# Eight key slots, earlier query loads, an earlier bias and maximum rows issued by ScalarE in an attention between two feed-forward layers

## The chip, the cores and the metric

One core of one Trainium2 chip. The metric is the device time of one execution in microseconds. The engines are called PE (TensorE), ScalarE (ACT), VectorE (DVE), POOL (GpSimd) and SP (SyncE, which only issues transfers here).

## The reference

```python
x = x + 0.5 * ffn(layernorm(x))          # 2048 x 256 -> 2048 hidden -> 256, gate/up/down from packed 4-bit codes
x = x + attn(layernorm(x))               # 16 heads of 16, 2048 positions, causal softmax, q/k/v/o with biases
x = x + 0.5 * ffn(layernorm(x))          # the same weights again
```

All arithmetic of the reference is float32. The causal attention is `softmax(q k^T / 4 + mask) v`, followed by `o @ Wo.T + bo`.

## The kernel before

The 2048 positions are four blocks of 512. The kernel runs the first feed-forward layer over the four blocks, with the weight decoding, the projections to queries, keys and values, and some early row maxima threaded into it. The projected queries and keys are split into three bf16 parts each and written to DRAM with 96 rows per head; they are loaded back in groups.

**Steps.** The attention runs over 160 steps. A *group* is four heads of one block of 512 queries (16 groups, `groups`), and a *step* is one group with one block of 128 keys. Steps 0 to 47 (groups 0 to 7) serve the query blocks 0 and 1. Then the second feed-forward layer runs over blocks 0 and 1; then steps 48 to 159 (groups 8 to 15) serve blocks 2 and 3, and the feed-forward layer over these ends the kernel. Groups begin at steps 0, 4, 8, 16, 24, 28, 32, 40 and 48, 60, 76, 88, 104, 116, 132, 144. The last four steps of a group are masked: their scores, exponentials and weighing cover 512, 384, 256 and 128 columns.

In a step PE makes four scores (`score`, L857), one a head, ScalarE takes their exponentials (L1339; in the tails, when no maxima are left, two in one instruction, L1344), POOL masks the diagonal tiles (`mask_prob`, L677), and PE weighs the values (`weigh`, L946, eight matmuls), one step behind. Scores go through three PSUM banks, so score *n* waits for exponential *n* - 3.

**Row maxima.** The exponentials need the row maximum ahead of time, and the score matmul subtracts it with three additional rows: the queries' tile has three rows with the maximum in three bf16 parts, the keys' tile has three *constant rows* of -1. So each group's maxima are computed some groups ahead: PE makes a score tile of 128 queries by up to 512 keys (`maxima`, L881 and L885), VectorE reduces it (L1553; L1556 where the tile is masked), POOL splits the maximum into three parts (`split_max`, L662 to L669), PE turns it (`turn_max`, L896), ScalarE copies it to `max_rows` (`copy_max`, L1270), and SP transfers it into the queries' tile (`max_row`, L540). There are 640 maximum tiles: 67 within the first feed-forward layer, 125 in steps 4 to 36, 127 within the second layer's first half, 321 in steps 50 to 137. They go through three PSUM banks of their own.

**What sets the order.** `max_steps` gives each maximum its step: the first one that the quota allows (`quota`, `late_quota`), but not before the step in which its key slot and its query slot come free plus two. `turn_at` is the step in which a group's maxima are turned and copied: two steps behind its last maximum. Before the change these are steps 1, 14, 18, 22, 30, 38 for groups 2 to 7 and steps 49, 72, 80, 101, 110, 131, 139 for groups 9 to 15; groups 0, 1 and 8 are turned within feed-forward layers.

**Loads.** Queries have four slots (`queries`), so a group's queries are loaded when the group four before it is done. Keys and values come in 24 loads of four heads by 512 keys (`loads`, `load_keys`: one transfer of keys, L531, and two of values, L535) into six slots (`key_slot`), each freed in the step that `keys_free` gives. SP issues all transfers in program order: behind the last projections it waits in `outs_landed` until every row has landed in DRAM, loads Wo and bo, and then runs `step_loads(d)`, which for each step issues the maximum rows turned in it, then the queries and keys whose slot that step frees. Each of them waits on SP for its own condition.

POOL runs in step order too: `add_bias` (L686) adds the output bias to the residual, one block in each of the steps 20 to 23, ahead of that step's masks.

The lines of `copy_max` on ScalarE:

```python
nc.scalar.activation(max_rows[:, g % 2, :], psum[0:NHQ * NPART * SUB, turn_bank(g), 0:P], ACT.Copy).then_inc(s["x_free"], 1)
act.wait_ge(s["x_free"], turn_use[g] + 1)
act.sem_inc(s["max_rows"], 1)
```

Of the kernel before, what the change touches and what calls it, by code (L numbers as in the profile page):

```python
# [43 lines left out]
KSLOTS = 6  # L44
# [8 lines left out]
def build_program(nc, h, Wq, bq, Wk, bk, Wv, bv, Wo, bo, gW, gS, uW, uS, dW, dS, out):  # L53
# [6 lines left out]
    with outer:  # L60
# [67 lines left out]
        def program(s, t):  # L128
# [48 lines left out]
            def key_slot(r):  # L177
                return (0, 1, 2, 3, 4, 5, 0, 2)[r] if r < N_LOADS_H else (1, 3, 4, 0, 5, 2)[(r - N_LOADS_H) % KSLOTS]

# [3 lines left out]
            def keys_free(r):  # L183

                before = loads_before(r)
                if not before:
                    return 0 if r < 4 else 7
# [23 lines left out]
            EARLY = 3  # L211

# [39 lines left out]
            def late_quota(d):  # L252
                whole, first = NHQ * len(chunks) - LATE, 2 * 32 - (N_MID - 112)
                return (d - 49) * first // 16 if d < 66 else first + (d - 65) * (whole - first) // 72

            def max_steps():

                at = [-2] * N_EARLY
                for n in range(N_EARLY, NHQ * len(chunks)):
# [9 lines left out]
                    ready = [keys_free(r) + 2] if r >= 4 else []  # L269
                    ready += [queries_free(g) + 2] if g >= QSLOTS else []  # L270
                    at.append(max([d, at[-1]] + ready))
# [110 lines left out]
            with ExitStack() as st:  # L382
# [61 lines left out]
                xt_even = tb("xt_even", [P, 2, PL, BT], F32R)  # L444
                xt_odd = tb("xt_odd", [P, 2, PL, BT], F32R)
# [17 lines left out]
                def keys(r):  # L463

                    slot = key_slot(r)
                    return (k_early, k_more, k_late)[slot // 2][:, slot % 2]
# [4 lines left out]
                with nc.Block() as block:  # L471
                    @block.sync
                    def _(sp):
# [68 lines left out]

                        def constant_rows(r):
# [38 lines left out]
                        for g in turned(1):  # L582
                            max_row(g)
# [9 lines left out]
                        constant_rows(5)  # L593
                        load_keys(4)
# [3 lines left out]
                        outs_landed(NB - 1)  # L598
# [3 lines left out]

                        def step_loads(d):
                            if d > 1:
                                for g in turned(d):
                                    max_row(g)
                            for g in range(QSLOTS, NG_A):
# [15 lines left out]
                        for d in range(1, SPLIT + 1):  # L623
                            step_loads(d)
                        store(0)
                        for g in MID_TURNS.values():
                            max_row(g)
                        store(1)
# [7 lines left out]
                    def _(pool):  # L636
# [54 lines left out]
                        for first, end in HALVES:  # L691
# [4 lines left out]
                            for d in range(first, end):  # L696
                                if 20 <= d < 20 + NB:
                                    add_bias(d - 20)
# [8 lines left out]
                    def _(pe):  # L707
# [127 lines left out]
                        def score(d, j):  # L835
# [4 lines left out]
                            if kb == 0 and j == 0:  # L840
# [3 lines left out]
                                if g == 4:  # L844
                                    pe.wait_ge(s["ones"], 96)
# [1006 lines left out]
```

## Time and profile before

| | |
|---|---|
| median of 3 runs | 1065.89 us (1065.36 to 1067.67) |
| the profiled execution | 1067.03 us, span 1065.3 us |
| PE busy | 1017.7 us (96%) |
| VectorE, ScalarE, POOL busy | 696.6, 553.5, 97.2 us |
| first attention stretch (steps 0 to 47) | about 342 to 480 us |
| second attention stretch (steps 48 to 159) | about 647 to 922 us |
| mean granted clock of PE | 0.992 of 2.4 GHz |

The rows below come from views of one execution. In a timeline row stand the start in us, the duration in us, the engine, line and operation, what it writes and reads with the shapes, how many instructions are merged (x4), and in brackets how long the engine had been idle before and what ended that. PEld is PE's loading of weights, which runs beside its matmuls. SPq is SP's queue of transfers; its duration is that of the issue, not of the movement. The durations of matmuls of which several run side by side overlap. A busy PE is not a PE at its peak.

### The profile page before, as it was taken

The page shows a single profiled execution, that of the slowest core. Times are in us where ns is not written, and L with a number is a line of the kernel's source. Part 1 is how long each engine was busy: PE and PEld are TensorE (multiplying, and loading weights), DVE is VectorE, ACT ScalarE, POOL GpSimd, SP SyncE. Part 2 cuts the span into 40 slices and gives each one's busy share as a digit, 9 for nine tenths or more (in the row PEclk, how much of TensorE's full clock was granted, in tenths as well). Part 3 has the DMA queues.
Part 4 walks back from the last instruction along what each step waited for, and adds up shares of the span by engine and source line. Part 5 has one row for each costly group of instructions (what it writes and reads, how often), then busy time and mean ns, then how long its engine had stood idle before and what let it go on. Part 6 is the DMA issues. An engine that isn't in the chain of part 4 may idle for free.

```text
span 1065.3 us, 23388 instructions
## 1 busy us (share of the span) xinstructions
PE 1017.7 (96%) x9514; PEld 702.5 (66%) x9514; DVE 696.6 (65%) x1605; ACT 553.5 (52%) x1008; POOL 97.2 (9%) x337
## 2 busy tenths in 40 slices
PE   5999999999999788989999999999999999999998
PEld 4888888887887444348877774344444434588887
DVE  7986545557547668845778875879889861443333
ACT  6754442442443667763322226877887877633232
POOL 0000000000001326320000000111011111100000
PEclk9999999999999989999999999999999999999999
DMA  7010043043031453121000000111120100000000
GB/s 205 2 28 8 7 133 71 7 133 71 1 87 52 105 142 85 48 68 35 1 1 21 1 1 22 36 43 37 43 72 3 42 3 2 2 1 1 20 1 20
DMA packets 85181, 44.18 MB, mean 41 GB/s; under 512 B 47954, under 2 KB 85074, under 8 KB 85074
## 3 DMA queue, kind: packets, MB, share of 16 engines
q1 hardware_dynamic: 85074, 42.69, 15.3%
q8 instruction: 75, 1.23, 0.5%
q14 instruction: 32, 0.26, 0.1%
HBM read 25.63 MB, written 16.78 MB: 40 GB/s over the span
## 4 chain that ended last, share of the span: by engine, by line
PE 83%; DVE 7%; ACT 3%; issue 2%; DMA 2%; POOL 1%; SPq 0%; ACTq 0%; POOLq 0%; DVEq 0%
PE psum L1016 17%; PE psum L763 15%; PE psum L857 10%; PE psum L946 9%; PE psum L1035 8%; PE psum L778 8%; PE psum L885 6%; PE psum L881 3%; DVE attn_part_max L1553 2%; PE psum L810 2%; ACT attn_prob L1344 2%; PE psum L991 1%; PE psum L822 1%; PE psum L123 1%; PE psum L958 1%
## 5 line engine op out<-in xcount | busy, mean ns | idle before, releaser
L1339 ACT ACTIVATE attn_prob<-psum 128x512 f32<-128x512 f32 (+3 forms) x508 | 237.0, 545 | 79.9 <-PE psum L857 78.1
L1553 DVE TENSOR_REDUCE attn_part_max<-psum 128x1 f32<-128x512 f32 x384 | 241.5, 684 | 36.7 <-PE psum L885 18.6
L763 PE MATMUL psum<-ffn_xt,all_w_hi 128*128 128x512 f32 x512 | 167.8, 409 | 0.0
L946 PE MATMUL psum<-attn_prob,attn_vals 128*32 128x512 f32 (+3 forms) x1280 | 148.8, 539 | 6.7 <-POOL attn_prob L677 6.2
L1556 DVE CUSTOM_DVE_ANT_0 attn_junk<-psum,attn_mask 128x128 bf16<-128x128 f32 (+3 forms) x256 | 116.0, 488 | 48.1 <-PE psum L885 31.1
L1380 ACT ACTIVATE ffn_act_out<-psum 128x512 f32<-128x512 f32 x64 | 38.3, 598 | 144.8 <-PE psum L1016 144.1
L1035 PE MATMUL psum<-all_w_hi,ffn_inner 128*128 128x256 f32 x512 | 103.8, 287 | 0.2
L763 PEld LDWEIGHTS psum<-ffn_xt,all_w_hi 128*128 128x128 f32 x512 | 91.8, 190 | 17.2
L778 PE MATMUL psum<-all_w_hi,ffn_inner 128*128 128x256 f32 x512 | 101.5, 282 | 0.3 <-DVE all_x L1504 0.2
L763 PE MATMUL psum<-ffn_xt,all_w_lo 128*128 128x512 f32 x256 | 101.6, 397 | 0.0
L677 POOL TENSOR_SCALAR_AFFINE_SELECT attn_prob<-attn_prob 128x128 f32<-128x128 f32 x256 | 71.8, 298 | 241.2 <-ACT attn_prob L1339 180.3
L1217 ACT ACTIVATE ffn_act_out<-psum 128x512 f32<-128x512 f32 x64 | 38.2, 597 | 100.5 <-PE psum L763 100.2
L1492 DVE TENSOR_TENSOR ffn_inner<-ffn_act_out,ffn_inner 128x512 fp32r<-128x512 f32 x64 | 44.1, 689 | 65.8 <-ACT ffn_inner L1223 65.6
L1016 PE MATMUL psum<-ffn_xt_odd,all_w_hi 128*128 128x512 f32 x256 | 86.0, 417 | 0.0
L778 PEld LDWEIGHTS psum<-all_w_hi,ffn_inner 128*128 128x128 f32 x512 | 82.6, 188 | 3.5 <-issue 1.0
L1016 PE MATMUL psum<-ffn_xt_even,all_w_hi 128*128 128x512 f32 x256 | 84.3, 411 | 0.2 <-DVE ffn_xt_even L1650 0.2
L1035 PEld LDWEIGHTS psum<-all_w_hi,ffn_inner 128*128 128x128 f32 x512 | 82.7, 189 | 2.2 <-DVE ffn_inner L1655 0.6
L1660 DVE TENSOR_TENSOR ffn_act_out<-ffn_act_out,psum 128x512 f32<-128x512 f32 x64 | 43.8, 684 | 60.6 <-ACT ffn_act_out L1380 60.2
L1386 ACT ACTIVATE ffn_inner<-ffn_act_out 128x512 fp32r<-128x512 f32 x64 | 40.4, 631 | 63.9 <-PE psum L1035 53.9
L778 PE MATMUL psum<-all_w_lo,ffn_inner 128*128 128x256 f32 x256 | 71.5, 279 | 0.0
L1035 PE MATMUL psum<-all_w_lo,ffn_inner 128*128 128x256 f32 x256 | 71.5, 279 | 0.0
L1497 DVE TENSOR_TENSOR ffn_act_out<-ffn_act_out,psum 128x512 f32<-128x512 f32 x64 | 43.8, 684 | 33.0 <-ACT ffn_act_out L1217 32.4
(162 smaller groups left out, 1657.3 us busy)
## 6 DMA issues: line engine op xcount, KB each, us to landing
qk_rows<-qkv_parts SPq DMA_DIRECT2D x16, 384.0 KB, 2.6
qk_rows<-qkv_parts SPq DMA_DIRECT2D x16, 256.0 KB, 3.0
attn_k_early<-qk_rows SPq DMA_DIRECT2D x9, 384.0 KB, 3.6
attn_q_early<-qk_rows SPq DMA_DIRECT2D x8, 384.0 KB, 3.9
attn_vals<-v_rows SPq DMA_DIRECT2D x48, 64.0 KB, 3.8
attn_q_more<-qk_rows SPq DMA_DIRECT2D x8, 384.0 KB, 3.6
attn_k_more<-qk_rows SPq DMA_DIRECT2D x8, 384.0 KB, 4.6
attn_k_late<-qk_rows SPq DMA_DIRECT2D x7, 384.0 KB, 3.5
```

What stands on the lines that cost most here:

```text
L677: nc.gpsimd.affine_select(out=tile, in_=tile, compare_op=ALU.is_ge, fill=0.0, base=0, pattern=[[1, P]], channel_multiplier=-1).then_inc(s[ ...
L763: last = nc.tensor.matmul(psum[:, 2 * m + q % 2, :], w_part[a][:, 3 * g + m, pl, o:o + P], xt[:, b % 2, c, pl, :], start=(n == 0), stop=(n ...
L778: last = nc.tensor.matmul(psum[:, ACC + i // 2, (i % 2) * H:(i % 2 + 1) * H], inner[:, a, q % 2, i * P:(i + 1) * P], w_part[e][:, 3 * (c / ...
L857: last = nc.tensor.matmul(psum[r:r + 32, score_bank(n), at:BT], keys(key_load(g, c))[part, j, o * P + r:o * P + r + 32], queries(g)[part, ...
L885: last = nc.tensor.matmul(psum[k:k + 32, max_bank(n), 0:cols], queries(g)[0:KR, hd, i * P + k:i * P + k + 32], keys(r)[0:KR, hd, 0:cols], ...
L946: last = nc.tensor.matmul(psum[32 * hd:32 * hd + 32, O0, at:BT], vals[:, key_slot(r) * SUB + kb % SUB, VALUES_AT[hd]:VALUES_AT[hd] + 32], ...
L1016: last = nc.tensor.matmul(psum[:, 2 * m + q % 2, :], w_part[a][:, 3 * g + m, pl, o:o + P], xt2[b % 2][:, c, pl, :], start=(n == 0), stop=( ...
L1035: last = nc.tensor.matmul(psum[:, ACC + i // 2, (i % 2) * H:(i % 2 + 1) * H], inner2[:, a, q % 2, i * P:(i + 1) * P], w_part[e][:, 3 * (c ...
L1339: nc.scalar.activation(prob[:, n % PRING, at:BT], psum[:, score_bank(n), at:BT], ACT.Exp).then_inc(s["exp"], 1)
L1492: nc.vector.tensor_tensor(inner[:, 1, k % 2, :], act_out[:, k % 2, :], as_f32(inner[:, 0, k % 2, :]), ALU.subtract).then_inc(s["inner_lo"], 1)
L1553: nc.vector.tensor_reduce(to, psum[:, bank, :], AX.X, ALU.max).then_inc(s["max_read"], 1)
L1556: nc.vector.tensor_tensor_reduce(out=junk[:, hd % 2, 0:cols], in0=psum[:, bank, 0:cols], in1=mask[:, BT - cols:BT], scale=1.0, scalar=STAR ...
```

## The change

- `KSLOTS` is 8 instead of 6. The two new slots lie in `k_last`, a tile in the memory of `xt_odd`, and in a longer `vals`. `key_slot` is one table of 24 entries: loads 14 and 15 use slots 7 and 6, later loads are redistributed. `last_keys` on SP waits until the gate and up products of the second layer's first half are done, then issues the constant rows and the loads 14 and 15. PE waits for these rows at group 10.
- `max_steps`: the late quota is one straight line over 90 steps from step 48 on; no step from 48 on takes more than four maxima; a maximum's distance from the step that frees its slot is two steps in the first stretch and three in the second, and none for what was free by step 48. The turns of groups 10 to 13 move from steps 72, 80, 101, 110 to 68, 77, 99, 108; the others stay.
- The queries of groups 4 and 5 are issued by `first_queries`, the first behind the constant rows of loads 4 and 5, the second behind the last projected rows; `outs_landed` moves behind the loads of step 18.
- `add_bias` runs in steps 16 to 19.
- The transfer of the maximum rows moves from SP to ScalarE's queue, behind `copy_max`, for every turn within the attention (13 of 16).

```diff
-KSLOTS = 6
+KSLOTS = 8
...
-                return (0, 1, 2, 3, 4, 5, 0, 2)[r] if r < N_LOADS_H else (1, 3, 4, 0, 5, 2)[(r - N_LOADS_H) % KSLOTS]
+                return (0, 1, 2, 3, 4, 5, 0, 2, 1, 3, 4, 0, 5, 2, 7, 6, 1, 3, 4, 0, 5, 2, 7, 1)[r]
...
-                    return 0 if r < 4 else 7
+                    return 0 if r < 4 else 7 if r < N_LOADS_H else SPLIT + 1
...
+            STEP_MAX, DELAY = 4, (2, 3)
...
-                whole, first = NHQ * len(chunks) - LATE, 2 * 32 - (N_MID - 112)
-                return (d - 49) * first // 16 if d < 66 else first + (d - 65) * (whole - first) // 72
+                return (d - SPLIT + 1) * (NHQ * len(chunks) - LATE) // 90
...
-                    ready = [keys_free(r) + 2] if r >= 4 else []
-                    ready += [queries_free(g) + 2] if g >= QSLOTS else []
-                    at.append(max([d, at[-1]] + ready))
+                    ready = [free + DELAY[d >= SPLIT] for free in (keys_free(r), queries_free(g)) if free and not free <= SPLIT <= d]
+                    d = max([d, at[-1]] + ready)
+                    at.append(d + 1 if at[-STEP_MAX:] == [d] * STEP_MAX and n >= LATE else d)
...
+                with ExitStack() as st_keys:
+                    k_last = tensors(st_keys, "attn")("k_last", [P, 2, NHQ, BT], BF16)
                 xt_odd = tb("xt_odd", [P, 2, PL, BT], F32R)
...
+                        def first_queries(g):
+                            sp.wait_ge(s["weighted"], queries_free(g))
+                            load_queries(g)
...
                         outs_of(2)
-                        for g in turned(1):
-                            max_row(g)
...
                         constant_rows(4)
                         constant_rows(5)
+                        first_queries(QSLOTS)
                         load_keys(4)
                         load_keys(5)
                         for n in (2, 3):
                             out_part(NU * (NB - 1) + n)
-                        outs_landed(NB - 1)
+                        first_queries(QSLOTS + 1)
                         sp.wait_ge(s["xt_turned"], len(NORMS))
...
+                        def last_keys():
+                            sp.wait_ge(t["gu"], 2 * NQ)
+                            for r in range(N_LOADS_H + 6, N_LOADS_H + 8):
+                                constant_rows(r)
+                                load_keys(r)
+
                         def step_loads(d):
-                            if d > 1:
-                                for g in turned(d):
-                                    max_row(g)
-                            for g in range(QSLOTS, NG_A):
+                            for g in range(QSLOTS + 2, NG_A):
...
                             step_loads(d)
+                            if d == 18:
+                                outs_landed(NB - 1)
                         store(0)
                         for g in MID_TURNS.values():
                             max_row(g)
+                        last_keys()
                         store(1)
...
-                                if 20 <= d < 20 + NB:
-                                    add_bias(d - 20)
+                                if 16 <= d < 16 + NB:
+                                    add_bias(d - 16)
...
+                                if g == NG_H + 2:
+                                    pe.wait_ge(s["ones"], 128)
...
                             act.sem_inc(s["max_rows"], 1)
+                            if turn_at[g] > 0:
+                                nc.scalar.dma_start(queries(g)[KR:KR + NPART, :, :].rearrange("r a (i t) -> r (a i) t", t=P),
+                                                    max_rows[:, g % 2, :]).then_inc(s[f"max_in{g % 4}"], 16)
```

## Rows read from the trace of the kernel before

**Rows 1.** Busy time by stretch: length, engines, PE clock, DMA share, GB/s

```profile
740.00:760.00 20.00, 19.78 (x324) 8.62 (x320) 19.46 (x35) 15.06 (x35) 4.19 (x15) 1.00 0.08 23
...
980.00:1000.00 20.00, 20.00 (x117) 17.48 (x116) 6.72 (x11) 5.51 (x9) 0.00 (x0) 1.00 0.00 0
```

**Rows 2.** Timeline, steps 8 to 15; the 376.46 row is the chain's

```profile
376.46 0.29 PE psum L946 x8
...
381.98 0.94 SPq L524 DMA_DIRECT2D attn_q_early<-qk_rows  x2
...
384.76 1.57 ACT L1339 ACTIVATE attn_prob<-psum 128x512 f32<-128x512 f32 x3 [0.44 <-PE psum L857]
...
388.80 0.10 PEld L885 LDWEIGHTS psum<-attn_k_late,attn_q_early 96*32 96x32 bf16 x4 [3.78 <-DMA attn_q_early<-qk_rows]
...
390.52 1.82 ACT L1339 ACTIVATE attn_prob<-psum 128x384 f32<-128x384 f32 x4 [0.61 <-PE psum L857]
393.92 0.38 ACT L1339 ACTIVATE attn_prob<-psum 128x256 f32<-128x256 f32 x1 [1.58 <-PE psum L857]
...
396.11 0.92 ACT L1339 ACTIVATE attn_prob<-psum 128x128 f32<-128x128 f32 x4 [0.60 <-PE psum L857]
```

**Rows 3.** Busy time by stretch, behind the two waits for loads

```profile
390.10:393.40 3.30, 3.30 (x44) 1.46 (x40) 1.47 (x8) 1.77 (x4) 2.01 (x9) 0.50 0.67 157
...
693.90:697.30 3.40, 3.40 (x44) 1.34 (x40) 1.18 (x8) 1.54 (x3) 0.00 (x0) 0.50 0.00 0
```

**Rows 4.** Steps 20 to 24: POOL's timeline, the chain, busy time by stretch

```profile
408.52 0.29 POOL L677 TENSOR_SCALAR_AFFINE_SELECT attn_prob<-attn_prob 128x128 f32<-128x128 f32 x1 [5.05 <-ACT attn_prob L1339]
...
411.38 2.33 POOL all_x L686
...
415.60:418.50 2.90, 1.74 (x44) 0.96 (x39) 2.52 (x5) 1.03 (x4) 2.90 (x6) 1.00 0.00 0
418.50:421.30 2.80, 1.86 (x40) 0.95 (x28) 2.05 (x5) 2.06 (x4) 2.80 (x6) 1.00 0.00 0
421.30:424.40 3.10, 2.90 (x56) 1.74 (x60) 1.87 (x13) 2.13 (x5) 2.13 (x9) 1.00 0.41 128
```

**Rows 5.** Timeline, steps 65 and 66, where key load 14 is first read

```profile
688.95 1.03 SPq L535 DMA_DIRECT2D attn_vals<-v_rows  x2
...
691.44 1.09 ACT L1339 ACTIVATE attn_prob<-psum 128x512 f32<-128x512 f32 x2 [0.54 <-PE psum L857]
693.52 0.13 PEld L885 LDWEIGHTS psum<-attn_k_early,attn_q_more 96*32 96x32 bf16 x4 [2.47 <-issue]
...
696.85 2.07 ACT L1339 ACTIVATE attn_prob<-psum 128x512 f32<-128x512 f32 x4 [1.70 <-PE psum L857]
```

**Rows 6.** ScalarE's timeline; the issues of maximum rows (ns: least, median, most)

```profile
658.60 2.06 ACT L1339 ACTIVATE attn_prob<-psum 128x512 f32<-128x512 f32 x4 [0.39 <-PE psum L857]
...
710.02 0.26 ACT L1270 ACTIVATE attn_max_rows<-psum 48x128 bf16<-48x128 f32 x1
710.40 1.57 ACT L1339 ACTIVATE attn_prob<-psum 128x512 f32<-128x512 f32 x3
...
733.49 2.06 ACT L1339 ACTIVATE attn_prob<-psum 128x512 f32<-128x512 f32 x4 [0.55 <-PE psum L857]
...
876.14 2.85 ACT L1344 ACTIVATE attn_prob<-psum 128x1024 f32<-128x1024 f32 x3 [0.17 <-ACT attn_max_rows L1270]
...
L540 SPq DMA_DIRECT2D attn_q_early<-attn_max_rows x8: 705/728/786, 257.0 to 803.1; - x8
```

**Rows 7.** Timeline, steps 131 and 132

```profile
854.46 0.73 SPq L540 DMA_DIRECT2D attn_q_more<-attn_max_rows  x1
...
856.68 0.10 PEld L857 LDWEIGHTS psum<-attn_q_more,attn_k_early 99*32 99x32 bf16 x4 [1.24 <-DMA attn_q_more<-attn_max_rows]
```

**Rows 8.** VectorE's timeline, unmasked maxima back to back

```profile
741.29 6.07 DVE L1553 TENSOR_REDUCE attn_part_max<-psum 128x1 f32<-128x512 f32 x10 [0.30 <-PE psum L885]
```

**Rows 9.** Timeline, step 48

```profile
649.32 1.11 PE L857 MATMUL psum<-attn_q_early,attn_k_early 99*32 99x512 bf16 x8 [1.61 <-ACT attn_prob L1339]
```

More of the change, by code:

```diff
@@ L465, in keys @@
                     slot = key_slot(r)
-                    return (k_early, k_more, k_late)[slot // 2][:, slot % 2]
+                    return (k_early, k_more, k_late, k_last)[slot // 2][:, slot % 2]
                 def rows(w):
@@ L1819, in build_program @@
                   "part_out0 part_out1 v_out0 v_out1 v_out2 v_out3 ")
-        A_SEMS = ("q_in0 q_in1 q_in2 q_in3 kv_in0 kv_in1 kv_in2 kv_in3 kv_in4 kv_in5 max_in0 max_in1 max_in2 max_in3 made ones scored exp masked weighted "
+        A_SEMS = ("q_in0 q_in1 q_in2 q_in3 kv_in0 kv_in1 kv_in2 kv_in3 kv_in4 kv_in5 kv_in6 kv_in7 max_in0 max_in1 max_in2 max_in3 made ones scored exp masked weighted "
                   "biased o_copied max_scored max_read x_full x_free row_max max_step max_parts max_rows rden ")
```

## The prediction

> **What bounds it now.** I read the page's shares first (the table above): PE is busy 96% of the span, so only time that PE spends waiting, or at half clock, can be had. Then the busy time by stretch [rows 1]: a feed-forward stage (980 to 1000 us) runs PE without a gap, while the attention over steps 0 to 47 (342 to 480 us) and 48 to 159 (647 to 922 us) shares the time between PE, ScalarE and VectorE. The edits touch these two stretches alone. There a step of four full exponentials takes ScalarE 2.06 us; steps with three row-maximum scores start 2.46 us apart, ScalarE waiting 0.39 us for PE, and steps with four start 2.61 us apart, with 0.55 us of wait [rows 6]. PE is the pace there; one more maximum costs a step 0.15 us. VectorE reads full maxima at 0.61 us each (ten in 6.07 us) [rows 8], so four take 2.43 us: in the masked steps at a group's end, where scores, exponentials and weighing are short, VectorE is the pace. A repair on PE's side can be worth less than the wait that it removes, because VectorE comes next.
>
> **Early query loads.** SP issues the last rows of keys, waits until they have landed, loads Wo and bo, and only then loads the queries of groups 4 and 5, at 381.98 us; PE's first maximum of group 4 waits 3.78 us for them, until 388.80 us [rows 2]. Behind that stall the clock is at 1.2 GHz (0.50 granted) with PE fully busy, after 3.3 us without work [rows 3]. ScalarE's starts size the whole: 5.76 us from step 12 to 13 and 3.40 us from 13 to 14 [rows 2], against 2.46 us for such a step undisturbed and 2.19 us for the masked step behind it (393.92 to 396.11): 4.5 us. After the change group 4's queries go out behind the constant rows, about 369 us, some 15 us before their use. The queries of group 5 wait for step 7's weighing, which ends at 376.75 us [rows 2]; Wo and bo are queued behind that wait and still start sooner than now. The wait for landed rows moves behind step 18, ahead of the first load that reads the last block (step 20). Late next is VectorE, which has four full maxima in steps 15 and 16; so I take 4.2 us. Ends: 3.3 us (PE's bare idle time, the clock falling anyway) and 4.5 us.
>
> **Bias at steps 16 to 19.** Four additions of 2.33 us each stand in POOL's queue; now at least three lie between masks of steps 20 to 23, on the chain [rows 4]. POOL was idle 5.05 us before the mask at 408.52 us [rows 4], and the additions need only bo and the last normalisation, so they fit behind the masks of step 15 (four times 2.33 plus 1.1 us for splitting group 4's maxima is 10.4 us, and some 11 us lie there); one that is late costs only what it overhangs. But VectorE is busy 2.52 of 2.90, 2.05 of 2.80 and 1.87 of 3.10 us in the three stretches held up [rows 4]: idle 2.36 us, all that an earlier mask can give before VectorE binds. I take 2.0 us; ends 1.1 us (VectorE's first two gaps) and 2.4 us (all three).
>
> **Eight key slots.** Key load 14 shares slot 1 with load 8, is free at step 64 and is read at step 66. Its last values are issued at 688.95 us and PE's maximum starts at 693.52 us, after 2.47 us of idle weight loading [rows 5]; the half clock follows again [rows 3]. From step 65 to 66 it is 5.41 us [rows 5] instead of 2.46: 2.9 us (ends 2.0, the gap less the half microsecond that weight loading idles in such a step anyway, and 3.0). With slots 6 and 7, loads 14 and 15 are issued while the first feed-forward pair ends, 13 and 21 steps before use; the least distance of the later loads grows from 3 steps to 11, so no later load takes this wait's place. The price is eight DMAs ahead of an output store on SP (two new ones of constant rows, and six moved: keys, and values at 1.03 us a load [rows 5]), some 4 us from about 642 us, beside matmuls: nothing; if the cover went, only a store would be late, and the first key load that follows it on SP is due at step 64. PE's new wait for the constant rows is at step 76, long after.
>
> **Maxima spread over 90 steps, at most four each.** Seven of the 321 maxima move to steps 48 and 49, which have none. Worked out from the planner: unmasked steps 50 to 137 have 38 fours in place of 42 (0.6 us), and masked group ends 12 in place of 15. Going by VectorE's 0.61 us, three ends gain about 0.6 us and the one at steps 56 to 59 loses 0.8 us: 0.9 us net. Against that, steps 48 and 49 begin after PE has idled 1.61 us behind the first exponential [rows 9] and run partly at half clock, which is free now because PE has nothing more to do: with seven maxima about 1.0 us. Sum: a gain of 0.5 us; ends a loss of 1.5 us (all seven in a slow clock) and a gain of 2.0 us.
>
> **Transfers issued by ScalarE.** This is the expensive part. SP takes 0.72 us to issue one such transfer [rows 6]; no row shows ScalarE issuing one. Thirteen turns move (all but groups 0, 1 and 8). Each stands after the first exponential of its step; ScalarE already waits there for its own copy, and copy and wait take 0.38 us [rows 6]. That uses up what it has to wait for PE anyway (0.39 us, or 0.55 us with four maxima). If the issue holds ScalarE as long as SP, it holds up the three exponentials behind it, and PE's score banks with them. Five turns (steps 18, 68, 77, 99, 108) lie in unmasked steps: 0.38 + 0.72 less 0.39 or 0.55 is 0.71 or 0.55 us, 0.64 us each, 3.2 us. Step 139 is in the tail, where ScalarE runs without a pause [rows 6]: 0.7. Step 38: 0.3, step 49 (slow clock): 0.4. Steps 14, 22 and 30 have short exponentials under VectorE's pace: 0.5 together. Step 1 lies under a chain of normalisation, and at step 131 PE waits for the transfer itself: 0. Sum 5.1 us lost. Ends: 0 (issued beside running exponentials) and 13 times 0.84 us (the issue, and again the 0.12 us from the copy's end to the next exponential [rows 6]), 10.9 us. A gain is nearly excluded: SP issued its transfer 0.07 us after the copy ended (854.39), and PE waited 1.24 us for the landing at step 132 [rows 7]; that stays. What SP is spared gives nothing, as its loads then have 11 steps to spare.
>
> The Trainium skill (DMA: Bandwidth & Descriptors, Issuing engines are not separate DMA queues) says that spreading issue over engines saves only sequencer time; by it this part brings nothing, as SP's time is not short here. Its Perfetto Trace Analysis (Per-instruction lifecycle) has a compute instruction leave the sequencer for a wait queue, but a DMA hold it until the descriptors are made. By that the loss is 13 times the issue less ScalarE's slack, and the end at 0 falls away.
>
> **Sum.** 4.2 + 2.0 + 2.9 + 0.5 = 9.6 us gained, 5.1 lost: 4.5 us less. The profiled execution took 1067.03 us (span 1065.3), so 1062.5 by it; it lies 1.14 us above the median of the runs, 1065.89, and against the median I give 1061.4 us.
>
> **Rivals.** (1) The issue costs ScalarE nothing in the way: 9.6 us gained, 1056.3 us. For it: ScalarE is busy 15.06 of 20 us [rows 1]. Against: its wait in the turn's own step is used up already. Chance 0.18. (2) Only the bare waits go: the clock still falls nearby, and VectorE takes what POOL gives. Then 3.3 + 2.0 + 0 + 0 = 5.3 us gained against 5.1: 1065.7 us. For it: VectorE's 19.46 of 20 us [rows 1]. Against: both falls of the clock [rows 3] came right behind a wait that the change takes away. Chance 0.20. (3) Slower: ScalarE's issue, 0.84 us at each of the 13 turns with nothing hidden, 10.9 us, against gains at their low ends and no gain from the spreading (3.3 + 1.1 + 2.0 = 6.4): 1070.4 us. It decides from 0.49 us a turn with those gains, from 0.74 us with all 9.6. Chance 0.09. That the edits don't do what they say: the loads might still be late on SP; the plan leaves over ten steps, so this is in (2). My forecast has 0.53.
>
> **Numbers.** The bounds all at once would give 1054.0 to 1071.9 us; for 8 in 10 I take 1056.0 (rival 1 and a little) to 1066.6 (rival 2 and a little). About 0.2%, 2.1 us, is what a measurement of this kernel can tell. Faster by more: 0.50 of the forecast's 0.53, rival 1 whole and 0.03 of rival 2, 0.71. Within: 0.03 and 0.17, 0.20. Slower: rival 3, 0.09.
>
> **What would show it.** Early loads: no wait of PE for query rows near 385 us, full clock at 390. Slots: no gap at key load 14, near step 62. Bias: four additions back to back before step 20's masks, VectorE without gaps in steps 20 to 25. ScalarE: an issue row of about 0.7 us after each copy of a maximum row, and the following step starting 3.1 to 3.2 us after its own in unmasked steps. I am wrong if those steps keep 2.5 to 2.6 us (rival 1), if VectorE is full while the span is unchanged (rival 2), or if masked and early turns show the 0.8 us too (rival 3).

## The result, and the profile after

| | before | after |
|---|---|---|
| median | 1065.99 us (4 runs, 1065.36 to 1067.67) | 1054.22 us (4 runs, 1053.63 to 1055.21) |
| profiled execution | 1067.03 us | 1054.76 us |
| its span, mean granted clock | 1065.3 us, 0.992 | 1053.0 us, 0.998 |

The ratio is 0.9888 [0.9871, 0.9905]: 11.8 us less, where 4.5 less was forecast. It lies 1.8 us below the low end of the range.

I first cut both spans at the start of the weighings of steps 0 and 48 and at the end of those of steps 47 and 159, which are plain in PE's timeline. In us:

| stage | before | after | difference |
|---|---|---|---|
| first feed-forward, to step 0's weighing | 345.10 | 342.47 | -2.6 |
| steps 0 to 47 | 134.85 | 129.12 | -5.7 |
| second feed-forward, first half | 171.73 | 171.21 | -0.5 |
| steps 48 to 159 | 270.08 | 268.75 | -1.3 |
| second feed-forward, second half | 143.55 | 141.47 | -2.1 |

5.2 us of the 12.3 come from stages in which the change edits next to nothing. That was not in my sum at all, and the experiments had to find it.

**Where the named waits went.** PE's weight loading in the kernel after, the first two maxima that read group 4's queries: the first waits for nothing, where 3.78 us stood in [rows 2], and the second for VectorE.

```profile
382.88 0.11 PEld L898 LDWEIGHTS psum<-attn_k_late,attn_q_early 96*32 96x32 bf16 x4
...
383.53 0.10 PEld L898 LDWEIGHTS psum<-attn_k_late,attn_q_early 96*32 96x32 bf16 x4 [0.27 <-DVE attn_part_max L1572]
```

SP's timeline of the kernel after: group 4's queries go out at 366.00 us and group 5's at 375.00 us, ahead of Wo; before, both went at 381.98 us [rows 2].

```profile
366.00 0.43 SPq L526 DMA_DIRECT2D attn_q_early<-qk_rows  x1
...
375.00 0.86 SPq L526 DMA_DIRECT2D attn_q_early<-qk_rows  x1
375.91 0.62 SPq L605 DMA_DIRECT2D proj_raw_o<-in_L_attn_Wo  x1
```

Busy time by stretch, kernel after (columns as in [rows 1]): behind group 4's first maxima the clock is full [rows 3 had 0.50], and VectorE is busy in every moment from 404 to 413 us, where steps 20 to 23 run, as the step on the bias said [rows 4 had it idle]. The last row is steps 65 and 66, where the clock was at 0.50 behind the wait for key load 14 [rows 3].

```profile
390.10:393.40 3.30, 3.24 (x68) 1.62 (x68) 3.27 (x14) 2.35 (x6) 3.14 (x5) 1.00 0.00 0
404.00:407.00 3.00, 3.00 (x62) 1.47 (x57) 3.00 (x6) 1.80 (x5) 2.11 (x9) 1.00 0.56 152
407.00:410.00 3.00, 2.98 (x61) 1.08 (x50) 3.00 (x6) 1.94 (x8) 1.55 (x6) 1.00 0.22 35
410.00:413.00 3.00, 2.79 (x54) 1.40 (x56) 3.00 (x7) 1.97 (x5) 1.26 (x6) 1.00 0.03 5
682.50:688.50 6.00, 6.00 (x96) 2.38 (x92) 5.54 (x13) 4.61 (x9) 0.83 (x4) 1.00 0.30 64
```

POOL's timeline of the kernel after shows three of the additions back to back (the fourth stands ahead of them), over before step 20's first mask, and VectorE's shows sixteen maxima in one row.

```profile
394.24 7.06 POOL L697 TENSOR_TENSOR all_x<-all_x,proj_bias_o 128x1024 f32<-128x1024 f32 x3
402.37 0.29 POOL L688 TENSOR_SCALAR_AFFINE_SELECT attn_prob<-attn_prob 128x128 f32<-128x128 f32 x1 [1.07 <-ACT attn_prob L1355]
```

```profile
404.03 9.65 DVE L1569 TENSOR_REDUCE attn_part_max<-psum 128x1 f32<-128x512 f32 x16
```

SP issues the keys of loads 14 and 15 by 636.37 us; PE's first load of weights from `k_last`, the tile of the two new slots, is at 673.4 us, so they have 37 us to land (the second line is a summary by tile: least, median, most ns, first and last start).

```profile
636.37 0.43 SPq L533 DMA_DIRECT2D attn_k_last<-qk_rows  x1
```

```profile
L898 PEld LDWEIGHTS psum<-attn_k_last,attn_q_more x320: 92/97/99, 673.4 to 848.4; 96*32 96x32 bf16 x160
```

ScalarE's timeline of the kernel after, steps 67 to 69, then the turn of step 139. The issue holds ScalarE: after the copy comes 0.75 us of issue, and the next exponential starts 0.91 us after the copy's end, where 0.12 us lay between them before [rows 6]. The step started 2.60 us after its predecessor (688.53 less 685.93) as always; the next starts at 691.64 us, 3.11 us later. The bracket puts the 0.91 us down to PE's score; that the issue makes the gap is shown by `a_sp` (experiment 5), which has the same turn without the issue and without the gap.

```profile
685.93 2.06 ACT L1355 ACTIVATE attn_prob<-psum 128x512 f32<-128x512 f32 x4 [0.39 <-PE psum L870]
688.53 0.60 ACT L1355 ACTIVATE attn_prob<-psum 128x512 f32<-128x512 f32 x1 [0.54 <-PE psum L870]
689.03 0.26 ACT L1283 ACTIVATE attn_max_rows<-psum 48x128 bf16<-48x128 f32 x1
689.39 0.75 ACTq L1288 DMA_DIRECT2D attn_q_more<-attn_max_rows  x1
690.20 3.54 ACT L1355 ACTIVATE attn_prob<-psum 128x512 f32<-128x512 f32 x7 [0.91 <-PE psum L870]
...
864.71 0.26 ACT L1283 ACTIVATE attn_max_rows<-psum 48x128 bf16<-48x128 f32 x1
865.07 0.76 ACTq L1288 DMA_DIRECT2D attn_q_more<-attn_max_rows  x1
865.93 2.86 ACT L1360 ACTIVATE attn_prob<-psum 128x1024 f32<-128x1024 f32 x3 [0.97 <-PE psum L870]
```

The Trainium skill (Perfetto Trace Analysis, Per-instruction lifecycle) has a DMA hold the issuing sequencer until its descriptors are made; this trace agrees, with 0.75 us of ACTq between a copy and an exponential.

All issues of maximum rows, kernel after (ns: least, median, most). ScalarE takes 754 ns, SP 737 for its three: the issue takes much the same time on either, so what counts is what waits behind it.

```profile
L1288 ACTq DMA_DIRECT2D attn_q_more<-attn_max_rows x8: 742/754/1330, 342.5 to 865.1; - x8
L1288 ACTq DMA_DIRECT2D attn_q_early<-attn_max_rows x5: 742/754/755, 397.0 to 787.1; - x5
L542 SPq DMA_DIRECT2D attn_q_early<-attn_max_rows x3: 705/737/790, 254.6 to 571.2; - x3
```

**What I had not looked for.** The gate/up products of the last stage, 960 to 1020 us, by form (count, busy us, mean ns of one). First the kernel before, then the kernel after: the same instruction with the same shapes, PE busy 60.00 of 60 us and the clock at 1.00 in both, takes 395 and 390 ns. The durations overlap; from start to start, the mean over 950 to 1035 us, of pairs that follow each other directly, is 233.1 ns before and 228.8 ns after.

```profile
L1016 PE MATMUL psum<-ffn_xt_even,all_w_hi 128*128 128x512 f32 x56 | 17.6, 395 | 0.0
```

```profile
L1029 PE MATMUL psum<-ffn_xt_even,all_w_hi 128*128 128x512 f32 x39 | 12.1, 390 | 0.0
```

There are 1536 such matmuls of 512 columns and 1536 of 256 (down) in the kernel. Leaving out the intervals that other work stretches, the first feed-forward's 768 went from 232.7 to 229.7 ns (2.3 us), the second's from 232.7 to 230.8 and from 233.1 to 228.8 (0.7 and 1.7 us); the down products from 119.2 to 118.2 and from 117.4 to 116.0 ns (0.8 and 1.1 us). The sum, with the last stage's down products taken for the whole second layer, is 6.6 us; the three stages became 5.2 us shorter. So the change of cadence, the time from start to start, is large enough to be all of it.

### The profile page after: what moved, and what is told of

The parts are those of the page before. It is cut to its first block, busy times and chain, and to the rows that moved or that the text cites. A ratio compares the mean times of both kernels' runs of the same rounds, so it can differ in the third digit from the quotient of the medians.

```text
span 1053.0 us, 23390 instructions
## 1 busy us (share of the span) xinstructions
PE 1012.0 (96%) x9514; PEld 695.8 (66%) x9514; DVE 696.3 (66%) x1605; ACT 552.3 (52%) x1008; POOL 98.5 (9%) x337
## 4 chain that ended last, share of the span: by engine, by line
PE 82%; DVE 8%; ACT 5%; issue 3%; DMA 2%; ACTq 0%; SPq 0%; POOL 0%; DVEq 0%; POOLq 0%
PE psum L1029 17%; PE psum L774 15%; PE psum L870 9%; PE psum L959 8%; PE psum L1048 8%; PE psum L789 8%; PE psum L898 7%; PE psum L894 3%; DVE attn_part_max L1569 3%; ACT attn_prob L1360 2%; PE psum L821 1%; PE psum L123 1%; ACT attn_prob L1355 1%; PE psum L1004 1%; DMA qk_rows<-qkv_parts 1%
## 5 line engine op out<-in xcount | busy, mean ns | idle before, releaser
L959 PE MATMUL psum<-attn_prob,attn_vals 128*32 128x512 f32 (+3 forms) x1280 | 145.6, 529 | 4.3 <-POOL attn_prob L688 3.5
L1676 DVE TENSOR_TENSOR ffn_act_out<-ffn_act_out,psum 128x512 f32<-128x512 f32 x64 | 43.8, 685 | 58.8 <-ACT ffn_act_out L1396 58.5
L1360 ACT ACTIVATE attn_prob<-psum 128x1024 f32<-128x1024 f32 (+3 forms) x66 | 53.6, 868 | 23.3 <-PE psum L870 22.0
```

The lines of the kernel that those rows point to most:

```text
L959: last = nc.tensor.matmul(psum[32 * hd:32 * hd + 32, O0, at:BT], vals[:, key_slot(r) * SUB + kb % SUB, VALUES_AT[hd]:VALUES_AT[hd] + 32], ...
L1360: nc.scalar.activation(prob[:, n % PRING:n % PRING + 2, at:BT], psum[:, bank:bank + 2, at:BT], ACT.Exp).then_inc(s["exp"], 2)
```

## The experiments

The change lengthens the values tile from 24 to 32 blocks of 67 float32: 8576 bytes per partition in place of 6432. Every tile behind it, among them the feed-forward's inputs (`xt`) and `inner`, which the dense matmuls read, moves by 2144 bytes. The first theory was therefore **placement**: the same matmul takes another time at another address. Its rival was **clock and neighbours**: other traffic, or where the half clock falls. The medians below come from four batches, each with its own runs of the kernel before, which took 1064.76, 1065.07, 1064.61 and 1065.59 us; the ratios are to these. All 78 of them together have a median of 1064.9 us, 1.0 us below the four runs of the table above (1065.99).

**1. Placement alone: `b_pad2144`.** The kernel before, with 2144 bytes that nobody uses.

```diff
                 vals = tb("vals", ...)
+                pad = tb("pad", [P, 536], F32)
```

> The kernel before with 2144 unused bytes behind the values' tile, just what the two new slots add there, so that every tile behind it stands where it stands in the changed kernel. The run with 32 bytes made gate and up matmuls follow each other faster (229.7 ns against 232.7) and down matmuls slower (121.1 against 119.2), so the place of the stationary tile inner counts as well. Theory: with both tiles at the changed kernel's places this one gains all that the changed kernel gained outside the attention: 5 to 6 us below before. Rival (the places are only part of it, something else of the change speeds the feed-forward stages): 1.5 us or less, as with 32 bytes.

Measured: 1059.61 us (1058.71 to 1060.44), ratio 0.9954 [0.9941, 0.9966]. Not one instruction computes anything else, and 5.5 us are gone by the medians (4.9 by the ratio). By stages: 341.81, 135.35, 171.18, 268.44 and 141.48 us; the last one is the kernel after's 141.47. In the same stretch as above:

```profile
L1017 PE MATMUL psum<-ffn_xt_even,all_w_hi 128*128 128x512 f32 x48 | 14.8, 390 | 0.0
```

This kernel's first attention still has the long wait for group 4's queries and the half clock behind it (0.57 granted from 387 to 391 us), so 390 ns does not hang on those. That was the theory's 5 to 6 us, and its rival (1.5 us or less) falls. The other rival, traffic of neighbours, can be looked for in the traces: of the gate/up products between 950 and 1035 us, those that ran while VectorE and ScalarE both stood idle (nine tenths of the interval or more) follow each other every 233.4 ns before (71 of them) and every 228.8 ns after (75). The difference is as large as that of all together, so traffic of these two engines doesn't make it.

**2. Other amounts: `b_pad32`, `b_pad64`, `a_pad32`.** The same line with another length, on the kernel before (b) and after (a).

```diff
+                pad = tb("pad", [P, 8], F32)     # b_pad32, a_pad32; [P, 16] in b_pad64
```

> The kernel before with an unused tile of 32 bytes a partition behind the values' tile; nothing else moves. Theory of the address: the values' tile of before is 24 x 67 x 4 = 6432 bytes long, 100.5 times 64, so every tile behind it (the feed-forward inputs xt and inner among them) starts 32 bytes off a multiple of 64; with eight slots it is 8576 = 134 x 64. Matmuls that read such tiles are some 1.5% slower in the pure feed-forward stages. Then this kernel gains what the changed one gains outside the attention: 4.5 to 5.5 us below before (about 1060.8), the stretch from 940 to 1040 us showing 12 matmuls in 2.75 instead of 2.80 us. Rival (the two executions just differ, or the gain comes from the transfers): no difference, within 1 us of before.

> The same with 64 bytes: every tile behind moves, but stays 32 bytes off. Theory of the address modulo 64: no difference from before, within 1 us. If any shift of the tiles helps (another period, another neighbour), it is faster like the one with 32 bytes, 4.5 to 5.5 us.

> The changed kernel with the unused 32 bytes, which put its tiles 32 bytes off again. Theory of the address: the gain outside the attention is lost, 4.5 to 5.5 us slower than the changed kernel (1054.2), about 1059.2, and 7 us faster than before. Rival: 1054.2 as the changed kernel.

Measured: `b_pad32` 1063.36 us (1061.21 to 1065.71), 0.9985 [0.9973, 0.9998]; `b_pad64` 1064.88 us, 1.0011 [1.0000, 1.0023]; `a_pad32` 1062.63 us (1061.82 to 1063.71), 0.9984 [0.9974, 0.9994]. 32 unused bytes cost the kernel after 8.4 us of its 11.8. Its first and last stages went to 346.47 and 144.13 us. The theory of a place modulo 64 was wrong: it gave 4.5 to 5.5 us to both 32-byte pads, and the first gained 1.4 us while the second lost 8.4; only `b_pad64` came out as it said.

**3. One operand at a time: `a_pad_inner`, `a_pad_xt`.** On the kernel after, 32 bytes ahead of one of the two tiles in both feed-forward layers, and a second pad behind another tile.

```diff
+                    pad_in = tb("pad_in", [P, 8], F32)      # a_pad_inner: ahead of inner, both layers
+                    pad_out = tb("pad_out", [P, 8], F32)    # and behind act_out, first layer
...
+                    pad_xt = tb("pad_xt", [P, 8], F32)      # a_pad_xt: ahead of xt, first layer
+                pad_late = tb("pad_late", [P, 8], F32)      # and behind k_late
```

> The changed kernel with 32 unused bytes ahead of inner, and 32 behind it in the first layer, so that xt stays on a multiple of 64: only the tile inner, stationary in the down matmuls, is off. Theory: down matmuls slower by 2 to 3 ns each over 1536 of them, gate and up unchanged: 3 to 4 us slower than the changed kernel (1054.2). Rival (only the moving tile counts): 1054.2.

> The changed kernel with 32 unused bytes ahead of xt in both layers, inner left in its place. With inner alone off it took 1060.4, with both off 1062.6, against 1054.2. Theory (each tile has a part): 2 to 6 us slower than 1054.2. Rival (inner alone decides): 1054.2.

Measured: `a_pad_inner` 1060.42 us, 0.9965 [0.9952, 0.9978]; `a_pad_xt` 1062.14 us (1061.70 to 1062.66), 0.9971 [0.9959, 0.9983]. Each alone takes most of what both take together (1062.63), so the tiles don't add up one by one. In `a_pad_inner` the two pads moved `xt` by 64 bytes in the first layer, so only `a_pad_xt`, where `inner` stays in place, is a clean separation. The theory for `a_pad_inner` (gate/up products unchanged, 3 to 4 us) missed, and its last stage shows why this is more than a matter of one matmul and its own operands. There `xt` and the weights lie where they lie in the kernel after (`act_out` moves along with `inner`). Still the products of `xt_even` with `w_hi` take 394 ns where they took 390, and all gate/up products 231.1 ns from start to start where it was 228.8:

```profile
L1032 PE MATMUL psum<-ffn_xt_even,all_w_hi 128*128 128x512 f32 x48 | 15.0, 394 | 0.0
```

The other way round, `a_pad_xt` leaves `inner` and the weights in place, and the down products go from 116.0 to 117.9 ns.

**4. Which address counts: `a_sp_pad64`, `a_sp_pad128`, `a_sp_pad256`, `a_sp_all64`.** These start from `a_sp` (experiment 5), which has the kernel after's placement. Two theories stood: the tile's own address has to sit in a certain place, or its distance to the weights has to. The last kernel moves everything, weights too, by 64 bytes.

```diff
+                pad = tb("pad", [P, 16], F32)    # a_sp_pad64; [P, 32] and [P, 64] in pad128 and pad256
...
+        pad_all = sb("pad_all", [P, 16], F32)    # a_sp_all64: ahead of heads and the weights
         heads = sb(...)
```

> The changed kernel with SP issuing the maximum rows (1050.6), and 64 unused bytes behind the values' tile, so that all tiles behind it move but stay on a multiple of 64. If only the place modulo 64 counts: 1050.6, within 1 us. The kernel before moved by 64 bytes showed down matmuls at 118.8 ns instead of 117.4, so a longer period is likely: then 1 to 4 us slower, in the down matmuls alone.

> The changed kernel with SP issuing the maximum rows (1050.6), its tiles behind the values moved by 128 bytes. Moved by 64 bytes it took 1058.6. If the place counts modulo 128: 1050.6 again, within 1 us. If the period is longer or there is none: up to 8 us slower.

> The same moved by 256 bytes. A period of 128 or 256: 1050.6, within 1 us. No such period: between 1050.6 and 1059.

> The same with 64 unused bytes ahead of the weights, so that the weights w_hi and w_lo and all tiles behind them move together and keep their distances. If the distance between the weights and xt or inner counts: 1050.6, within 1 us. If the place itself counts: slower, as with 64 bytes behind the values (1058.6).

Measured, with the addresses of the compiled kernels. Distance is that of `xt` and `inner` (alike modulo 256) from the two weight tiles (alike too), modulo 256 bytes:

| kernel | distance | median us | gate/up, last stage, ns | last stage us |
|---|---|---|---|---|
| b_pad32 | 0 | 1063.36 | 229.2 | 142.95 |
| b_pad64 | 32 | 1064.88 | 232.8 | 143.86 |
| after | 64 | 1054.22 | 228.8 | 141.47 |
| b_pad2144 | 64 | 1059.61 | 228.8 | 141.48 |
| a_sp | 64 | 1050.63 | 228.8 | 141.46 |
| a_sp_pad256 | 64 | 1051.16 | 228.8 | 141.48 |
| a_sp_all64 | 64 | 1050.99 | 228.8 | 141.48 |
| a_pad32 | 96 | 1062.63 | 233.5 | 144.13 |
| a_sp_pad64 | 128 | 1058.62 | 231.7 | 143.95 |
| a_sp_pad128 | 192 | 1058.52 | 233.3 | 143.97 |
| before | 224 | 1065.99 | 233.1 | 143.55 |

`a_sp_pad64` (ratio 0.9946 [0.9933, 0.9958]) and `a_sp_pad128` (0.9934 [0.9921, 0.9946]) lose 8 us against `a_sp`, `a_sp_pad256` (0.9865 [0.9851, 0.9880]) nothing that shows. The expectation for `a_sp_pad64` (1 to 4 us, in the down products alone) missed: the gate/up products are slower too. In `a_sp_all64` (0.9861 [0.9845, 0.9878]) the tile's own address modulo 256 is the one it has in `a_sp_pad64`, the weights have moved along, and it is fast: the distance to the weights counts, not the address. These pads move `xt`, `inner` and all that lies behind the values together, so they don't say which of these distances it is. The same window of `a_sp_pad64`, and then of `a_sp_all64`:

```profile
L1035 PE MATMUL psum<-ffn_xt_even,all_w_hi 128*128 128x512 f32 x41 | 12.9, 394 | 0.0
```

```profile
L1035 PE MATMUL psum<-ffn_xt_even,all_w_hi 128*128 128x512 f32 x32 | 9.9, 390 | 0.0
```

**5. ScalarE's issue undone: `a_sp`.** The kernel after, with the maximum rows issued by SP as before.

```diff
+                        for g in turned(1):
+                            max_row(g)
...
+                            if d > 1:
+                                for g in turned(d):
+                                    max_row(g)
...
-                            if turn_at[g] > 0:
-                                nc.scalar.dma_start(queries(g)[KR:KR + NPART, ...], max_rows[:, g % 2, :])...
```

> The changed kernel with the maximum rows issued by SP again, as before. My prediction gave ScalarE's issuing a price of 5.1 us; the starts of the steps in the changed trace put it at 3.5 to 4. Theory: 3 to 4 us faster than the changed kernel (about 1050.6), no weighing behind steps 18, 49, 68, 108 and 139 late by 0.4 to 0.8 us. Rival 1 of the prediction (issuing costs nothing): 1054.2. Rival: SP's queue gets these transfers late behind its waits, slower than 1054.2.

Measured: 1050.63 us (1049.31 to 1051.41, 4 runs), 0.9868 [0.9848, 0.9888]: 3.6 us below the kernel after by the medians, which come from two batches (by the two ratios it is 2.1 us), and this kernel beats both. ScalarE's timeline of `a_sp` at the same turn: the copy, 0.12 us, the exponentials; the issue stands on SP's queue beside them.

```profile
687.39 0.60 ACT L1357 ACTIVATE attn_prob<-psum 128x512 f32<-128x512 f32 x1 [0.54 <-PE psum L875]
687.88 0.26 ACT L1288 ACTIVATE attn_max_rows<-psum 48x128 bf16<-48x128 f32 x1
688.26 3.66 ACT L1357 ACTIVATE attn_prob<-psum 128x512 f32<-128x512 f32 x7
```

```profile
688.21 0.74 SPq L542 DMA_DIRECT2D attn_q_more<-attn_max_rows  x1
```

Placed step by step against each other (end of each weighing), the kernel after falls behind `a_sp` by 0.72 us at step 18, 0.63 at 49, 0.52 at 68, 0.00 at 77, 0.30 at 99, 0.50 at 108, 0.07 at 131 and 0.80 at 139; at 14, 22 and 30 by nothing, at 38 by 0.60 that step 39 gives back. That is 3.5 us. The stretches agree in every kernel that shares them: steps 13 to 47 take 84.8 us in four traces with ScalarE's issue and 83.9 in five with SP's, steps 49 to 159 267.7 and 264.9 us, 3.7 us in all.

**6. ScalarE's issue alone: `b_act`.** The reverse of that edit, on the kernel before.

```diff
-                                for g in turned(d):
-                                    max_row(g)
...
+                            if turn_at[g] > 0:
+                                nc.scalar.dma_start(queries(g)[KR:KR + NPART, ...], max_rows[:, g % 2, :])...
```

> The kernel before with the maximum rows issued by ScalarE alone. From the changed kernel against its SP version the price was 3.6 us. Theory: 3 to 5 us slower than before (1065): 1068 to 1070. My prediction's price: 5.1 us. Rival (here the waits for loads at steps 11 and 65 hide it): under 2 us.

Measured: 1066.42 us (1064.51 to 1069.93), 1.0023 [1.0010, 1.0035]: 1.8 us by the medians, 2.4 by the ratio. That misses the theory's 3 to 5 us, and the medians fit its rival (under 2 us). But the waits for loads, which the edit doesn't touch, differ between traces by more than that: steps 11 and 12 took 5.65 us in this trace and 9.27 in that of the kernel before. Without steps 65 and 66, the steps 13 to 47 and 49 to 159 are 3.9 us longer than in the kernel before (0.72 at step 18, 0.84 at 49, 0.32, 0.30, 0.35 and 0.45 at 72, 80, 101 and 110, 0.80 at 139), while step 48 is 0.9 us shorter. So the price here is 3 to 4 us by the steps. Whether the waits for loads hide part of it, as the rival has it, can't be told from one trace of each kernel.

**7. One part at a time: `b_queries`, `b_bias`, `b_slots`, `a_oldquota`.** The kernel before with the early query loads alone; with the additions in steps 16 to 19 alone; with the eight slots, their loads and the new distances alone (and so with the moved tiles); and the kernel after with the old quota.

```diff
+                        first_queries(QSLOTS)                # b_queries
-                        outs_landed(NB - 1)
+                        first_queries(QSLOTS + 1)
...
+                            if d == 18:
+                                outs_landed(NB - 1)
...
+                                if 16 <= d < 16 + NB:        # b_bias
+                                    add_bias(d - 16)
...
-                return (d - SPLIT + 1) * (NHQ * len(chunks) - LATE) // 90      # a_oldquota
+                whole, first = NHQ * len(chunks) - LATE, 2 * 32 - (N_MID - 112)
+                return (d - 49) * first // 16 if d < 66 else first + (d - 65) * (whole - first) // 72
```

> The kernel before with the early query loads alone (first_queries, and the wait for landed rows behind step 18). My prediction: 4.2 us (3.3 to 4.5) faster. The starts of the steps in the changed trace show 3.3 + 1.4 = 4.7. Theory: 4 to 4.7 us below before. Rival (VectorE takes half of it back): 2 to 3.3 us.

> The kernel before with the bias at steps 16 to 19 alone. My prediction: 2.0 us (1.1 to 2.4); the changed trace shows steps 21 to 23 end 2.6 us earlier. Theory: 2.0 to 2.6 us below before. Rival (VectorE binds at once): 1.1 us or less.

> The kernel before with the eight slots alone (loads 14 and 15 early, 2144 bytes more of values), with the old queries, bias and quota, maximum rows from SP. It has two effects at once: the placement, 5.5 us by the padded kernel (1059.6), and key load 14's wait at step 65, 2.75 us in the profiled execution of before, though other executions of kernels with that wait show 0.9 to 1.9 us less of it. Theory: 1 to 3 us below the padded kernel, so 1056.6 to 1058.6. My prediction's step (2.9 us and nothing from placement) would be 1062.2. Rival (the wait moves to another load): 1059.6.

> The changed kernel with the old quota: no maxima at steps 48 and 49, the turns of groups 10 to 13 at their old steps 72, 80, 101, 110. My prediction gave the spreading a gain of 0.5 us (a loss of 1.5 to a gain of 2.0): 1054.7. The changed trace has gained 1.2 us at step 48 and lost it again by step 59. Theory: within 0.8 us of 1054.2. Rivals: over 1 us slower (spreading is worth something), or over 1 us faster (it costs).

Measured: `b_queries` 1062.28 us (1059.27 to 1062.87), 0.9969 [0.9957, 0.9980]; `b_bias` 1060.45 us (1059.25 to 1064.98), 0.9970 [0.9956, 0.9984]; `b_slots` 1057.09 us (1055.81 to 1060.14), 0.9933 [0.9918, 0.9949], 2.5 below `b_pad2144`, which shares its placement; `a_oldquota` 1055.48 us (1053.34 to 1055.72), 0.9911 [0.9897, 0.9924], its runs overlapping the kernel after's. `b_queries` lies below its theory (4 to 4.7 us) and `b_bias` above (2.0 to 2.6), by the medians 2.8 and 4.6 us, by the ratios 3.3 and 3.2; `b_slots` came as expected; `a_oldquota` was to stay within 0.8 us of the kernel after, and is 1.3 us slower by the medians, 0.7 in the traces.

The medians are blunt for terms of 2 us. The steps are sharper, since all 18 traces show the same steps, with or without each edit (us, end of weighing to end of weighing):

| | without the edit | with it | difference of means |
|---|---|---|---|
| steps 11 and 12, early queries | 5.53 to 9.27, mean 7.41 (7 kernels) | 4.58 or 4.59 (11) | 2.8 |
| steps 21 to 24, bias | 11.73 to 11.76 (7) | 9.40 or 9.41 (11) | 2.3 |
| steps 65 and 66, eight slots | 5.70 to 7.88, mean 6.54 (7) | 4.65 (old quota), 5.07 (new) | 1.9 and 1.5 |

The kernel before's own profiled execution stands at 9.27 and 7.88 us, the top of its column in both. Steps 21 to 23 alone are 2.6 us shorter with the bias moved, but step 24 is 0.24 us longer. In `b_pad64`, whose loads are the same, the wait for group 4's queries is 1.88 us, where [rows 2] had 3.78:

```profile
389.25 0.10 PEld L886 LDWEIGHTS psum<-attn_k_late,attn_q_early 96*32 96x32 bf16 x4 [1.88 <-DMA attn_q_early<-qk_rows]
```

## Why the prediction was wrong, by its own steps

**The step that failed is "The edits touch these two stretches alone".** They moved tiles under the dense stages. `b_pad2144` shows 5.5 us for that with nothing else changed, and `a_pad32` that 32 bytes take 8.4 us back. The text knew that the values tile grew and priced the eight slots by their transfers "beside matmuls: nothing"; it never asked what else lies behind a tile that grows. No view of the trace of before shows it either: [rows 1] has PE full in 980 to 1000 us, and a full PE was taken for one that can't be faster. Without these 5.5 us the kernel would be at 1059.7 us, within the range.

**Early queries, 4.2 us: the mechanism right, the size taken from one execution.** The wait is gone, and against its own execution the kernel after gains 4.7 us at steps 11 and 12. Over all traces it is 2.8, below the low end given (3.3), which was itself a wait of that one execution. How late those loads land differs between the traces by more than 3 us.

**Bias, 2.0 us: right, 2.3 measured.** VectorE did become the pace there, busy without a pause from 404 to 413 us, and its idle time of 2.36 us in the three stretches, named as the cap, is what was gained.

**Eight slots, 2.9 us: 3.2 against the profiled execution, 1.9 against the mean of seven** (7.88 and 6.54 us less 4.65). The same flaw as with the queries. Adding up the worst execution's waits overstates what an edit removes.

**Spreading, 0.5 us: unclear.** Against `a_oldquota` the kernel after is 0.7 us shorter in the traces and 1.3 by medians whose ranges overlap. Step 48 is 0.8 us shorter, steps 49 to 64 are 1.3 us longer, and 1.1 us are won back by the end; that fits the two-sided pricing, but the size is too small for these runs to settle.

**ScalarE's issue, 5.1 us: the mechanism right, 3.7 measured.** The issue takes 0.75 us and holds up the exponentials, and rival 1 (it costs nothing) falls, though its 1056.3 us lies nearer to the measured time than the forecast. Priced at 0.64 each, the five unmasked turns cost 0.72, 0.52, 0.00, 0.30 and 0.50 (2.0 in place of 3.2): part of the delay is taken up by the waits for PE in the steps behind, which I had counted for the turn's own step only. At step 77, which cost nothing, `a_sp` has ScalarE wait 0.76 us for PE before the next step, and the kernel after runs seven exponentials without a pause. The masked turns 14, 22 and 30 cost nothing in place of 0.5, step 38 nothing that lasts in place of 0.3; step 139 cost 0.8 for 0.7, step 49 0.6 for 0.4. The Trainium skill (DMA: Bandwidth & Descriptors, Issuing engines are not separate DMA queues) says that spreading issues over engines saves only sequencer time. By it nothing was to be won here, and the runs agree: giving the issues back to SP makes the kernel 3.6 us faster by the medians.

**The sum.** From the steps over all traces: 2.8 + 2.3 + 1.9 + 0.7 less 3.7 is 4.0 us, against 4.5 forecast. That they lie so close is luck: overstated gains (9.6 for 7.7) and an overstated price (5.1 for 3.7) cancelled. With 5.5 for the placement it is 9.5 of the 11.8 measured. The 2.3 us left are not placed by any run; 1.0 of them goes away if all runs of the kernel before (1064.9) are taken in place of the four of the table, and the runs of a single kernel spread by as much as the rest (1.6 us for the kernel after, 5.7 for `b_bias`). Against the one profiled execution all is there: 4.3 (steps 1 to 12) + 2.3 + 3.2 + 0.7 less 3.7, and 5.2 in the dense stages, is 12.0 of 12.3. Rival 2 (only the bare waits go) gave the early queries and the slots sizes near those measured, 3.3 and 2.0, but its mechanism falls: the clock is at 1.00 behind both former waits, and the bias brought 2.3 us where it had nothing. Rival 3 falls with the issue's price. `a_sp`, the change without ScalarE's transfers, lies with its padded copies `a_sp_pad256` and `a_sp_all64` below all others.

**Open.** Why a distance of 64 modulo 256 is fast; only multiples of 32 were tried, not all of them (160 is missing), and at distance 0 the gate/up products were nearly as fast (229.2 ns) while the down products were not (119.7). Which of the two tiles weighs more, and how moving one of them slows the products that read the other (`a_pad_inner`, `a_pad_xt`). That the reads of a matmul's two operands get in each other's way would fit a distance, but no run shows it, and these two kernels show that it can't be all.

## What to carry to other kernels

Before costing a stage at nothing because no line of it changes, look at which tiles an edit moves: a pad of a few bytes, run alone, separates placement from the edit itself. Where PE is full, the mean time of one matmul is still a quantity to compare between two kernels. And a wait that ends with a DMA should be sized from several executions or kernels, as the one at hand may be its worst.

## What the hardware showed that I had not expected

- A 512-column float32 matmul in a full stretch (950 to 1035 us), clock at 1.00: 228.8 to 235.0 ns from start to start by placement alone (235.0 in `a_pad_xt`); the 256-column ones 116.0 to 119.7 ns. On this kernel that is up to 8.4 us of 1054.
- Where both tiles had the same distance from the weights modulo 256 bytes, it was fast at 64 in every kernel, and slower at the six others tried. Moving one of the two tiles by 32 bytes slowed the products that read the other too, by 2.3 and 1.9 ns.
- The issue of a 48-partition transfer within SBUF takes 0.75 us on ScalarE (13 of them, 742 to 1330 ns) and 0.74 us on SP.
- Steps 11 and 12, in which PE waits for loads, took 5.5 to 9.3 us in seven kernels whose first queries are loaded alike, and 4.6 us in all eleven in which the queries come early.
